# Block 1 of a four-block map kernel: one contraction for eight tiles, straight into map layout, and one pair of hat chunks made on VectorE

## The diff under test

- The steps go round by round: a round is the four images' steps for the same rows, eight tiles. VALT keeps eight tiles' values. One contraction follows a round (run during the next round's first tile): 3 chunks x 4 images, with the weights as the stationary operand and 256 pixels as columns, image b into partitions 32b to 32b+31. So the sum comes out in map layout, and VectorE adds 256 columns to YACC once a round.
- The eight closing transposes go. Three rounds get ReLU and the addition early; the last 256 columns follow at the end. The new map is in RES, so a copy into X is added in block 2.
- Hat chunks 2 and 3 of every next fill are made on VectorE by min(d, 1) - 1, that is with the sign turned, behind the fourth product of the step's second tile. The weights of the taps concerned are negated once. ScalarE's groups become (0, 1), (4, 5, 6), (7, 8).
- GpSimd clears the larger VALT and YACC later; offsets are laid out in the new order of tiles.

```diff
-GROUPS = ((0, 1), (2, 3), (4, 5), (6, 7, 8))
-NEEDS = [1 + [c in g for g in GROUPS].index(True) for c in ((k * K + K - 1) * SPX // 512 for k in range(HALVES * K))]
        ...
+EARLY = (ROUNDS - 1) * RCOLS
+HAT_ORDER = [0, None, 1, 2]
        ...
-        VALT = sb("VALT", [CHUNK, NCHUNK * PT])
        ...
+        VALT = sb("VALT", [CHUNK, B, NCHUNK, RCOLS])
        ...
+            nc.gpsimd.memset(VALT[:, :, :, :], 0.0)
+            nc.gpsimd.memset(YACC[:, :], 0.0).then_inc(S0["y_zero"], 1)
        ...
-            def values(event):
+            def values(event, b, t):
                 act.wait_ge(S0["t_ready"], SEED + event + 1)
-                act.wait_ge(S0["w_ready"], SEED + event)
-                nc.scalar.copy(VALT[:, :], T_BANK[0:CHUNK, 0:NCHUNK * PT]).then_inc(S0["vt_done"], 1)
+                nc.scalar.copy(VALT[:, b, :, t * PT:(t + 1) * PT],
+                               T_BANK[0:CHUNK, 0:NCHUNK * PT].rearrange("p (q m) -> p q m", q=NCHUNK)
+                               ).then_inc(S0["vt_done"], 1)
        ...
-                    act.wait_ge(S0["hat_done"], SEED + fill0 * len(GROUPS) + len(GROUPS) - 1)
-                    column_hat(0, fill0, GROUPS[-1])
-                    with act.Fori(0, STEPS // 2) as i:
-                        for u in range(2):
-                            step = 2 * i + u
+                    with act.Fori(0, ROUNDS) as i:
+                        for b in range(B):
        ...
                             row_absolute(nfill)
+                            act.wait_ge(S0["hat_done"], nfill * ACT_GROUPS + SEED)
                             column_hat(1 - u, nfill, GROUPS[0])
-                            values(event0 + step * STEP)
+                            values(event0 + step * STEP, (b - 1) % B, 1)
                             absolute(1 - u, nfill, used, (2, 3))
                             row_hat(nfill)
-                            absolute(1 - u, nfill, used, (4,))
-                            column_hat(1 - u, nfill, GROUPS[1])
-                            absolute(1 - u, nfill, used, (5, 6))
+                            absolute(1 - u, nfill, used, (4, 5, 6))
                             column_hat(1 - u, nfill, GROUPS[2])
-                            values(event0 + step * STEP + 1)
+                            if b == 0:
+                                act.wait_ge(S0["w_ready"], round0 + i + (SEED + 1))
+                            values(event0 + step * STEP + 1, b, 0)
                             absolute(1 - u, nfill, used, (7, 8))
                             column_hat(1 - u, nfill, GROUPS[3])
+                    act.wait_ge(S0["y_done"], round0 + (SEED + ROUNDS))
+                    nc.scalar.activation(RES[:, 0:EARLY], YACC[:, RCOLS:RCOLS + EARLY], ACT.Relu,
+                                         bias=BIAS[:, 0:1]).then_inc(S0["half_made"], 1)
        ...
                         part = HAT[:, FILL_COLS + k * third:FILL_COLS + (k + 1) * third]
                         nc.scalar.activation(part, part, ACT.Copy, scale=0.0).then_inc(half_zero, 1)
-                        if k == 1:
-                            values(event0 + TILES)
        ...
             sample()
-            act.wait_ge(ld_w0, 128)
-            for j in range(2):
-                act.wait_ge(s["res_mm"], j + 1)
-                nc.scalar.activation(RES[:, j * 512:(j + 1) * 512], D_BANK[j][:, :], ACT.Relu,
-                                     bias=BIAS[:, 0:1]).then_inc(s["x_done"], 1)
+            act.wait_ge(s["y_zero"], 2)
+            nc.scalar.activation(RES[:, EARLY:HW], YACC[:, RCOLS + EARLY:], ACT.Relu, bias=BIAS[:, 0:1]).then_inc(s["x_done"], 1)
        ...
+                shifted_copies(n, X if n == 3 else RES)
+                if n == 1:
+                    nc.scalar.copy(X[:, :], RES[:, :]).then_inc(x_kept, 1)
        ...
+                for flipped in (WT0[64:CHUNK, 0, :], WT0[0:32, 1, :]):
+                    link(nc.vector.tensor_scalar(flipped, flipped, -1.0, None, ALU.mult))
        ...
+                def dve_hats(parity, fill):
+
+                    group = GROUPS[DVE_GROUP]
+                    hat = hat_fill(parity)[:, CHUNKS[group[0]][0]:sum(CHUNKS[group[-1]])]
+                    dve.wait_ge(s["abs_done"], fill * len(CHUNKS) + (group[-1] + 1 + SEED))
+                    nc.vector.tensor_scalar(hat, hat, 1.0, 1.0, ALU.min, ALU.subtract).then_inc(s["hat_last"], 1)
        ...
                                 z.rearrange("p (m r w) -> p m r w", m=nb, w=w),
                                 rowh.unsqueeze(2).to_broadcast([P, nb, CG, w]), ALU.mult)
                             ins.then_inc(s["z_free"], 1)
+                            if t == 1 and k == K:
+                                dve_hats(1 - parity, fill + 1)
        ...
-                    groups = GROUPS[1:-1]
-                    parts = [HAT[:, CHUNKS[g[0]][0]:sum(CHUNKS[g[-1]])] for g in groups]
+                    dve_hats(0, fill)
+                    parts = [HAT[:, CHUNKS[g[0]][0]:sum(CHUNKS[g[-1]])] for g in GROUPS[2:]]
        ...
-                def add_result(event, e, tpar):
-                    dve.wait_ge(s["w_ready"], SEED + event + 1)
-                    y = YACC[:, bass.ds(e * C, C)]
-                    nc.vector.tensor_tensor(y, W_BANK[:, tpar * C:(tpar + 1) * C], y,
-                                            ALU.add).then_inc(s["y_done"], 1)
+                def add_result(turn, i):
+                    dve.wait_ge(s["w_ready"], turn + (SEED + 1))
+                    y = YACC[:, bass.ds(i * RCOLS, RCOLS)]
+                    nc.vector.tensor_tensor(y, W_BANK[:, 0:RCOLS], y, ALU.add).then_inc(s["y_done"], 1)
        ...
-                                    dve.wait_ge(s["row_ready"], SEED + (fill0 + step) * STEP + t + 1)
-                                    tile_step(u, t, n00 + tile * 6, event0 + tile, tile0 + tile)
-                                    add_result(event0 + tile, (sub * STEP + t) * (B + 1) + b, t)
        ...
+                    with dve.Fori(0, ROUNDS) as i:
+                        for b in range(B):
+                            step = dve.snap(i * B + b)
+                            for t in range(STEP):
+                                tile = step * STEP + t
+                                dve.wait_ge(s["row_ready"], SEED + (fill0 + step) * STEP + t + 1)
+                                tile_step(b % 2, t, n00 + tile * 6, event0 + tile, tile0 + tile, fill0 + step)
+                                if b == 0 and t == 1:
+                                    add_result(round0 + i, i)
+
+                    dve.wait_ge(s["half_made"], v + 1)
+                    nc.vector.tensor_tensor(RES[:, 0:EARLY], RES[:, 0:EARLY], X[:, 0:EARLY], ALU.add).then_inc(s["half_added"], 1)
+                    dve.wait_ge(s["half_added"], v + 1)
+                    statistics(0, RES)
                     dve.wait_ge(s["val_ready"], SEED + (tile0 + TILES) * HALVES)
                     nc.vector.memset(SUMR[1], 0.0).then_inc(sum_zero, 1)
-                    add_result(event0 + TILES, B, 0)
+                    add_result(round0 + ROUNDS, ROUNDS)
        ...
-            for j in range(2):
-                dve.wait_ge(s["x_done"], j + 1)
-                half = slice(j * 512, (j + 1) * 512)
-                nc.vector.tensor_tensor(X[:, half], X[:, half], RES[:, half], ALU.add).then_inc(s["x_added"], 1)
-                dve.wait_ge(s["x_added"], j + 1)
-                ins = statistics(j)
-            link(ins)
+            nc.vector.memset(TMASK[:, :], 0.0).then_inc(s["y_zero"], 1)
+            dve.wait_ge(s["x_done"], 1)
+            nc.vector.tensor_tensor(RES[:, EARLY:HW], X[:, EARLY:HW], RES[:, EARLY:HW], ALU.add).then_inc(s["x_added"], 1)
+            dve.wait_ge(s["x_added"], 1)
+            link(statistics(1, RES))
        ...
-                def contract(event, wpar):
+                def contract(event, turn):
                     pe.wait_ge(s["vt_done"], SEED + event + 1)
-                    pe.wait_ge(s["y_done"], SEED + event)
+                    pe.wait_ge(s["y_done"], SEED + turn)
                     for q in range(NCHUNK):
-                        ins = nc.tensor.matmul(W_BANK[:, wpar * C:(wpar + 1) * C], VALT[:, q * PT:(q + 1) * PT],
-                                               wt[:, q, :], start=(q == 0), stop=(q == NCHUNK - 1))
+                        for b in range(B):
+                            ins = nc.tensor.matmul(W_BANK[b * C:(b + 1) * C, 0:RCOLS], wt[:, q, :], VALT[:, b, q, :],
+                                                   start=(q == 0), stop=(q == NCHUNK - 1))
        ...
+                    with pe.Fori(0, ROUNDS) as i:
+                        round_row = pe.snap(near * (4 * STEP * i) + general)
+                        for b in range(B):
+                            u = b % 2
+                            step = pe.snap(i * B + b)
+                            nfill = pe.snap(fill0 + step + 1)
```

(139 more changed lines are left out.)

5 lines of the change are left out of this document (2 added, 3 removed).

## What the kernel has to compute

```python
val = _bilinear(fg, py, px) * mask[:, :, :, None]            # 8 groups x 9 taps, sampled between pixels
wr = dcn_w.reshape(G, CG, CG, K * K)
out = jnp.einsum('bgtchw,goct->bgohw', val, wr) + dcn_b.reshape(1, G, CG, 1, 1)
feat_align = jax.nn.relu(out.reshape(B_, OUT_NC, H_, W_))
return feat_align + feat_arm
...
x = x + _L0_conv_ref(_gn(x), ...)
x = x + _L1_conv_ref(_gn(x), ...)
x = x + _L2_conv_ref(_gn(x), ...)
x = x + _L3_conv_ref(_gn(x), ...)
```

## Where the time went without the edit

| what | value |
|---|---|
| time, median of 3 (lowest to highest) | 514.3 us (513.63 to 515.12) |
| the profiled execution: its own time, its span | 514.86 us, 513.1 us |
| mean granted TensorE clock | 0.977 of full speed |
| busy in the span: TensorE matmul, VectorE, ScalarE, GpSimd | 467.1, 433.9, 411.2, 278.0 us |
| chain that ended last, by engine | TensorE 78%, VectorE 11%, ScalarE 5%, issue 4% |
| of it the products of block 1 (L1233) | 30% |
| after block 1's loop: last YACC sum starts; the aggregation of the next block's statistics starts | 281.67 us; 286.24 us |
| between these two: ReLU of 1024 columns in two, first addition, its statistics | 1.27, 0.69, 0.69 us |

### Its profile

How to read it: one execution, slowest core, us unless ns; L and a number is a source line. 1 busy time by engine, 2 the same in 40 slices (tenths; PEclk the granted TensorE clock), 3 DMA queues, 4 the chain that set the end, 5 groups by cost and what they waited for, 6 DMA issues and landing times.

```text
span 513.1 us, 11688 instructions
## 1 busy us (share of the span) xinstructions
PE 467.1 (91%) x3441; PEld 408.8 (80%) x3441; DVE 433.9 (85%) x719; ACT 411.2 (80%) x549; POOL 278.0 (54%) x191
## 2 busy tenths in 40 slices
PE   1897899999999999999999898999995599999994
PEld 0694799999999999999997346999991236899993
DVE  4898579988988998989897874898999887589897
ACT  5486899999999999999999797877765188787771
POOL 6244566666666566665667200588880000278884
PEclk9899899999999999999999999999997889999998
DMA  5500000000000000000000000000000000000001
GB/s 141 122 6 1 1 2 2 0 0 0 0 0 0 0 0 0 0 0 0 0 0 0 0 1 0 2 0 0 0 1 1 0 2 1 1 0 0 1 0 42
DMA packets 3504, 4.17 MB, mean 8 GB/s; under 512 B 1769, under 2 KB 2732, under 8 KB 3482
## 3 DMA queue, kind: packets, MB, share of 16 engines
q1 hardware_dynamic: 2956, 3.41, 2.5%
q10 hardware_dynamic: 528, 0.52, 0.3%
HBM read 2.36 MB, written 0.52 MB: 6 GB/s over the span
## 4 chain that ended last, share of the span: by engine, by line
PE 78%; DVE 11%; ACT 5%; issue 4%; POOL 1%; DMA 1%; DVEq 0%; ACTq 0%; POOLq 0%
PE PB L1233 30%; PE PB L1347 24%; PE PB L1217 6%; PE PB L1329 4%; PE PB L1248 4%; PE PB L1240 3%; DVE XR L773 3%; PE PB L1313 2%; PE PB L1173 2%; PE PB L1412 1%; PE PB L1184 1%; ACT HAT L671 1%; DVE BST L750 1%; DVE HAT L906 1%; DMA X<-in_x 1%
## 5 line engine op out<-in xcount | busy, mean ns | idle before, releaser
L1233 PE MATMUL PB<-ARENA,HAT 128*128 x1152 | 181.5, 300 | 0.3 <-issue 0.3
L1233 PEld LDWEIGHTS PB<-ARENA,HAT 128*128 128x128 f32 x1152 | 161.4, 190 | 3.1 <-issue 0.9
L826 DVE TENSOR_TENSOR PROD<-PB,ROWH 128x480 f32<-128x480 f32 x192 | 117.9, 653 | 22.6 <-PE PB L1233 19.5
L1347 PEld LDWEIGHTS PB<-ARENA,HAT 128*128 128x128 f32 x1152 | 128.8, 192 | 3.3 <-issue 3.3
L1347 PE MATMUL PB<-ARENA,HAT 128*128 x1152 | 129.1, 275 | 2.4 <-ACT ARENA L678 2.4
L671 ACT ACTIVATE HAT<-ROWH,PCONST 32x1152 f32<-32x1152 f32 x72 | 90.2, 1253 | 11.0 <-PE PB L1347 10.1
L524 ACT ACTIVATE HAT<-PB 128x512 f32<-128x512 f32 x153 | 85.5, 597 | 12.0 <-PE PB L1217 11.4
L400 POOL TENSOR_TENSOR PROD<-PROD 128x720 f32<-128x720 f32 x32 | 53.8, 1681 | 59.4 <-DVE PROD L826 59.4
L532 ACT ACTIVATE HAT<-HAT,PCONST 128x1024 f32<-128x1024 f32 x66 | 82.9, 1256 | 0.5
L838 DVE TENSOR_REDUCE VAL<-PROD 128x144 f32<-128x1440 f32 x64 | 78.8, 1273 | 4.8 <-DVE PROD L826 1.5
L1217 PE MATMUL PB<-ARENA,SELB 110*128 (+1 forms) x306 | 59.0, 274 | 3.7 <-ACT HAT L524 2.7
(11 more groups left out here) (156 smaller groups left out, 616.6 us busy)
## 6 DMA issues: line engine op xcount, KB each, us to landing
X<-in_x SPq DMA_DIRECT2D x1, 512.0 KB, 3.9
ARENA<-PROD SPq DMA_DIRECT2D x4, 128.0 KB, 2.8
out<-RES SPq DMA_DIRECT2D x1, 512.0 KB, 2.6
ROWD<-in_selb SPq DMA_DIRECT2D x1, 495.0 KB
TOGEN<-in_togen SPq DMA_DIRECT2D x1, 288.0 KB
WR<-in_wr SPq DMA_DIRECT2D x2, 144.0 KB, 2.4
ARENA<-RES ACTq DMA_DIRECT2D x2, 128.0 KB, 3.1
ARENA<-RES SPq DMA_DIRECT2D x2, 128.0 KB, 3.6
```

The lines of the kernel that those rows point to most:

```text
L826: ins = nc.vector.tensor_tensor(prod.rearrange("p (m r w) -> p m r w", m=nb, w=w), z.rearrange("p (m r w) -> p m r w", m=nb, w=w), rowh.un ...
L1233: ins = nc.tensor.matmul(o, lhs, rhs, start=True, stop=True)
L1347: ins = nc.tensor.matmul(Z_BANK[j * 2 + k][:, (t - a) * R_COLS:(t - a + 1) * R_COLS].rearrange("p (y o) -> p y o", y=R_WIN), HATR[:, parit ...
```

## Forecast, written ahead of the run

TensorE was taken to bound block 1's loop, VectorE next: 12.9 and about 13.0 us a step, with mutual waits 13.15, saving 10.5 us over 16 steps, plus 1.3 us at the end. Predicted 503 us, 8 in 10 between 497.5 and 509.5.

## Measured

The edit cost 3.8% of the run time.

The changed kernel takes 533.86 us (median of 4, 531.13 to 536.26) against 514.23 us before: a ratio of 1.0377, 95% interval 1.0351 to 1.0404. It is slower by 19.6 us. The four times are two pairs, 531.1 and 531.6 us, and 536.1 and 536.3 us. The traced execution is the longest of them; its span is 534.5 us against 513.1 us.

A forecast was written before the change was run, and what follows sets the result against it.

The forecast's parts named there:

- the loop's sum: Block 1's loop: TensorE 12.9 us and VectorE about 13.0 us a step, taken as 13.15 us, 0.66 less than before.
- the price of the hat on VectorE: Block 1's loop, VectorE: the hat over 1024 columns adds some 0.7 us a step, judged by 864 columns in 0.60 us.
- the gain from TensorE's saved time: Block 1's loop, TensorE: 1.22 us of contractions go and 0.35 us come, so 13.81 us a step becomes 12.9.
- VectorE's total of 13.0 us a step: Block 1's loop: about 12.7 us taken, about 0.5 less for two additions, 0.1 more for one, some 0.7 for the hat.
- ScalarE doesn't bind: Block 1's loop: ScalarE loses a hat of 1.15 us a step and won't be the limit.
- The end was to give 1.3 us: Block 1's end: last sum to aggregation falls from 4.6 to about 2 us; contraction and addition 0.7 longer, copy 0.4.
- The copy into X: Start of block 2: the copy holds up ScalarE by 0.4 us.
- The way to the other side: Loop: hat delays freeing of banks, TensorE stands, clock falls; step 14.0 us, time 516 us; slower given 0.07.

## Afterwards

### Why the prediction was wrong

Forecast were 503 us and 497.5 to 509.5 us; measured 533.9 us. Two terms of the loop's sum failed: the price of the hat on VectorE, by a mechanism that was not in the sum at all, and the gain from TensorE's saved time. What the start costs was left out.

**The main cause: the hat on VectorE waits for GpSimd.** The hat is the instruction over 1024 columns that makes two chunks of the next step's column hat on VectorE. The forecast took it at 0.7 us, from a scalar operation over 864 columns that took 0.60 us while GpSimd was idle. The instruction does take 0.68 us, but not where the change put it. Behind the fourth product of the second tile, GpSimd's addition of half of the rows (the half sum) has just begun; the hat ends 0.55 us after that sum in every step, and takes 1.83 us mostly. With the hat alone added to the kernel before, it took 532.4 us against 513.7, nearly all of the 19.6 us. With the hat moved ahead by two products, into GpSimd's idle time, and nothing else altered, it fell from 1.83 to 0.68 us; the loop went from 239.5 to 224.8 us and the median time from 533.9 to 521.3 us. Both of these medians stand over two levels of time, so the loop is the surer measure.

The Trainium skill's page "SBUF — State Buffer", section "SBUF: two separate sides", states that GpSimd and a VectorE operation that takes both of VectorE's ports share a pair of SBUF ports as an exclusive lock, held for a whole instruction, and that the other one blocks. The trace agrees: the hat ends at a fixed 0.55 us after the half sum, and GpSimd's next instruction is longer by 0.44 us. The Trainium skill's page "VectorE: DVE Perf Modes", section "Mode 2×_2P — use both read ports for one tensor", states that an f32 tensor_scalar, which has one tensor, can take both read ports when it works from SBUF to SBUF. The lengths agree: the hat's 1024 columns take 0.68 us, where a two-tensor operation over 864 columns takes 1.06 in block 2 of the kernel before.

**TensorE's saved time was counted in full.** The forecast took TensorE's work for what sets a step, and with the contractions mostly gone it put the step at 12.9 us. The lengths were right: 0.61 us for one contraction of before, 1.50 us for one of after (forecast 1.4). But TensorE's work is not all that sets the step. Each tile is a ring: TensorE transposes the last tile's VAL (the sampled values), makes three more products, VectorE multiplies the last of them and reduces for 2.46 us, and only then can TensorE transpose again. TensorE's work outside that ring, the contraction and the first three products, has to fit beside VectorE's reductions, and in the kernel before it just did: a step's reductions ended 0.13 us before the transposes. With the new contraction alone, the hats back on ScalarE, the step went from 13.81 to 13.70 us, and TensorE waited 12.9 us for VAL instead of 0.2. TensorE was busy all the time in the loop before, and that hid that two chains ended at nearly the same time. In the one tile of a round that has the new contraction, TensorE came late instead: its transposes stood 1.14 us behind the reductions, and the tile took 1.05 us more than the others. In all, the loop of that run was 2.1 us longer than before.

**VectorE's total of 13.0 us a step** was near, once the wait for GpSimd is left out: with the hat in GpSimd's idle time VectorE stood for 18.1 us ahead of its multiplies and reductions in 16 steps, 1.1 us of a step of 13.73, so 12.6 us were taken. **ScalarE doesn't bind:** right; ahead of its absolute values it stands idle for 25.6 us, 12.0 in the kernel before.

**The end was to give 1.3 us.** The forecast's own terms, 4.6 less 2, 0.7 and 0.4, give 1.5. From the last sum to the aggregation it took 2.92 us instead of 4.57 (forecast: about 2), and from the last transposes to the last sum 3.32 instead of 2.06 (forecast: 0.7 longer). But TensorE, without the closing transposes, stood for 3.32 us before the warm-up matmuls, 1.00 us before; its granted clock was 0.79 of full speed from 305 to 320 us, and from the aggregation to the first convolution of the next block it took 7.58 instead of 5.49 us. From the last transposes to the end of the kernel the change cost 1.8 us. The copy into X (forecast 0.4) cost nothing that shows: ScalarE begins to read the convolution 2.85 us after its start in both kernels.

**The start was left out.** The later and larger clears of VALT and YACC are on GpSimd while VectorE casts, and its casts wait for them. The trace of before already showed such a wait: a cast of 128 columns took 3.32 us there and ended 0.15 us after the last clear. The larger clears are worth up to 6 us: with the new contraction alone, three of ten times were near 514 us, six near 520.5 and one 522.0, and with the clears held back, in a run on another chip, all ten lay between 514.1 and 517.9 us.

**The way to the other side** that the forecast named was that the hat holds up banks, TensorE stands for it and the clock falls, 516 us. Slower by the hat was right. The size was a fifth (0.2 us a step forecast, 1.1 measured), because the wait for GpSimd was not seen; TensorE stood for VAL (25.6 us) and hardly for banks (0.8 us), and the clock in the loop stayed at full speed.

What stays open: the upper and the lower level of times were not traced in one and the same kernel, and of the changed kernel's times only one, 536.26 us, has a trace, so that its own two levels (531.1 to 531.6 and 536.1 to 536.3 us) are not shown to have the same cause.

### What to carry to other kernels

Ahead of moving an elementwise SBUF operation to VectorE, look at what GpSimd does at that very moment: a wait for it shows as a long busy instruction, not as idle time. Its length is read from a place where GpSimd works, not from one where it is idle. And what is gained by taking work from a busy engine is read from the chain of waits that closes each tile: how long before the engine comes to it is its next input ready? Where that is 0.1 us, taking 1.2 us of work away saves 0.1 us, as here.

### What the runs showed of the hardware that was not expected

- With the new contraction alone, a cast of 128 columns on VectorE took 5.88 us beside six clears on GpSimd that followed one another without a gap; VectorE didn't get in between. In the traced run of the changed kernel, which has the same clears, it did: there the same cast took 1.49 us, and the next one 3.97 us, ending 0.62 us after the clear of VALT. With the hat moved into GpSimd's idle time, again with the same clears, the cast took 0.60 us in the traced run, and it was a clear that became longer (3.77 us instead of 0.94). So the order of the two engines differs between traced runs with the same start; that it differs between the runs of one kernel, and so makes its two levels of time 6 us apart, is likely but was not traced.
- The wait goes both ways: GpSimd's subtraction of 1440 columns took 3.14 us on average in the changed kernel, where it begins while VectorE's hat is at work, and 2.68 us in the kernel before.
- VectorE's reductions over SBUF, beside the same GpSimd work, were as long as before (1652 and 1653 ns): not every VectorE operation waits.
